# Expert selection by tanh, a small silu ahead of each sine, values stationary, softmax sums from a column of ones, and new orders on all engines

### What does this kernel compute?

```python
# 1. conv attention in each image
f, g, hh = xf @ Wf + bf, xf @ Wg + bg, xf @ Wh + bh          # 128 -> 16 each
attn = softmax(f @ g.T)                                       # 256 x 256
t = gamma * (attn @ hh) @ Wv + bv + xf
# 2. on y = layernorm(t): 8 heads of 16 channels
c = cos(y + theta);  proj = cumprod(c);  proj[0] = prod(c[1:])
ctx = softmax(proj @ proj.T / 4) @ proj                       # per head
x1 = layernorm(y + ctx @ W_comb.T + b) * g1 + be1
ffn = relu((cos(x1[:8]) * cos(phi)) @ W1.T + b1) @ W2.T + b2  # 8 -> 512 -> 128
t = t + layernorm(x1 + ffn) * g2 + be2
# 3. on u = layernorm(t): 32 experts of 32 units, 2 chosen per token
sel = sigmoid(u @ expert_sel.T);  w = sel where among the top 2, else 0
t = t + sum_e w_e * relu(u @ keys_e) @ values_e
```

### Which lines change?

1. **Selection.** POOL's third norm makes half the inverse deviation (variance times 4 under the root), and its rinv is gone. The expert matrix keeps its sign. ScalarE makes SE = tanh(z·rstd), VectorE SG = (SE + 1)·rstd at once; the second pass and the reciprocal are gone.
2. **Sine set.** A new ScalarE step sin_table (9 times) makes one silu of 128x1 ahead of a group of sines. In the built program the table loads on ScalarE are 18 instead of 23: 9 ahead of the silus, 7 ahead of an Exp of attn_pair, one ahead of conv_scores, one at the start. No load stands ahead of tanh any more, whether a sine or an Exp came before it.
3. **Values stationary.** moe_out loads the values as weights and streams HWT: per group 2 products of 256 columns where there were 4 of 128. The result lies turned, so moe_output adds XTT instead of T1, the store writes 128 rows of 1 KB where there were 256 of 512 B, and the host turns the result back.
4. **Softmax sums.** HW gets a column of ones (129 instead of 128 columns); conv_output's product carries the sum, the accumulation leaves ScalarE, and VectorE's reciprocal moves from conv_turn into conv_output, behind the product.
5. **Idle matmuls** (61 instead of 52) write hidden_ps[1] throughout and wait for the last WT copy.
6. **Orders anew** on all five engines. Two lines of the table are shown.

```diff
 "tensor":
-        "ffn_output": (85, 113, 141, 170, 197, 214, 229, 244),
+        "ffn_output": (92, 118, 145, 174, 198, 218, 234, 252),
-        "moe_pair1": (122, 151, 181, 206, 226, 243, 259, 268),
+        "moe_pair1": (126, 157, 189, 208, 231, 253, 265, 277),
...
 PE moe_out
-                    for t in range(TB):
-                        last = mm(moe_ps[:, t * C:(t + 1) * C], HWT[:, k % 4, t * P:(t + 1) * P], val_sb[:, k, :],
-                                  start=(k == 0 and t == 0), stop=(k == EB - 1), skip_group_check=True)
+                    last = mm(moe_ps[:, 0:N], val_sb[:, k, :], HWT[:, k % 4, :], start=(k == 0), stop=(k == EB - 1),
+                              skip_group_check=True)
 ACT conv_scores
-                    last = fn(EA[:, b % 2, t, :], conv_bank(b)[:, t * N:(t + 1) * N], ACT.Exp, bias=nmx[:, b, t:t + 1],
-                              accum_out=den[:, b, t:t + 1])
+                    last = fn(EA[:, b % 2, t, :], conv_bank(b)[:, t * N:(t + 1) * N], ACT.Exp, bias=nmx[:, b, t:t + 1])
 ACT, new
+            def sin_table(i):
+                if i == 0:
+                    act.wait_ge(s_ones_set, 4)
+                fn(turned[:, i:i + 1], minushalf[:, 0:1], ACT.Silu)
 ACT moe_select
-                    last = fn(SE[:, b, t, :], ffn_ps[:, t * E:(t + 1) * E], ACT.Exp, scale=rstd[:, 3, b, t:t + 1])
+                    last = fn(SE[:, b, t, :], ffn_ps[:, t * E:(t + 1) * E], ACT.Tanh, scale=rstd[:, 3, b, t:t + 1])
 DVE moe_select
-                dve.wait_ge(s_u_rinv, b + 1)
...
-                    last = V.tensor_scalar(SE[:, b, t, :], SE[:, b, t, :], 1.0, rinv[:, b, t:t + 1], ALU.add, ALU.mult)
...
-                V.reciprocal(SG[:, b, :, 0:E], SE[:, b]).then_inc(s_sel_s, 1)
+                    last = V.tensor_scalar(SG[:, b, t, 0:E], SE[:, b, t, :], 1.0, rstd[:, 3, b, t:t + 1], ALU.add, ALU.mult)
 DVE conv_output
+                v = conv_bank(b)[:, 0:TB * (C + 1)].rearrange("p (t k) -> p t k", t=TB)
+                V.reciprocal(rden[:, b, :], v[:, :, C]).then_inc(s_crden, 1)
 DVE moe_output
-                V.tensor_tensor(OB[:, b % 2], tb_of(moe_ps[:, 0:TB * C]), T1[:, b], ALU.add).then_inc(s_out_sb, 1)
+                V.tensor_tensor(OB[:, b % 2, :], moe_ps[:, 0:N], XTT[:, b % 4, :], ALU.add).then_inc(s_out_sb, 1)
```

More of the change, by code:

```diff
@@ new lines @@
+        "prep_sel": (2,),
+        "conv_stack": (5, 12, 30, 51, 75, 113, 140, 166),
+        "conv_scores": (8, 16, 35, 54, 89, 117, 144, 170),
+        "conv_turn": (14, 19, 41, 65, 94, 120, 147, 178),
+        "conv_output": (17, 22, 50, 74, 96, 123, 150, 183),
+        "prep_keys": (18, 21),
+        "attn_transpose": (37, 61, 88, 109, 136, 158, 175, 199),
[6 rows of a table added]
+        "attn_turn": (64, 81, 110, 131, 155, 181, 204, 222),
+        "attn_back": (68, 85, 115, 135, 163, 185, 210, 227),
+        "prep_w1": (69,),
@@ new lines @@
+        "attn_combine": (71, 90, 119, 142, 167, 188, 213, 229),
+        "ffn_transpose": (82, 105, 132, 162, 190, 209, 228, 245),
+        "ffn_hidden0": (84, 111, 134, 165, 194, 212, 230, 247),
+        "ffn_hidden1": (87, 114, 141, 171, 196, 215, 232, 249),
+        "ffn_output": (92, 118, 145, 174, 198, 218, 234, 252),
+        "moe_transpose": (97, 125, 153, 182, 205, 224, 240, 257),
+        "moe_select": (100, 128, 156, 184, 207, 226, 242, 259),
+        "moe_pair0": (106, 148, 186, 203, 225, 248, 262, 269),
@@ L84 @@
+        "ffn_hidden1": (43, 63, 84, 108, 129, 142, 154, 161),
+        "moe_transpose": (50, 70, 94, 116, 134, 148, 157, 163),
+        "moe_select": (54, 75, 98, 120, 135, 149, 158, 164),
+        "moe_spread": (57, 83, 105, 125, 143, 156, 162, 165),
     },
     "vector": {
-        "conv_project": (0, 1, 10, 19, 30, 61, 89, 114),
-        "conv_stack": (2, 5, 16, 28, 40, 67, 93, 118),
-        "conv_scores": (3, 7, 18, 32, 46, 68, 96, 122),
+        "conv_project": (0, 1, 9, 17, 27, 57, 75, 105),
@@ new lines @@
+        "attn_transpose": (18, 29, 43, 60, 83, 104, 118, 140),
+        "prep_attn": (20,),
+        "attn_turn": (32, 39, 61, 79, 107, 122, 145, 157),
+        "attn_combine": (34, 46, 66, 87, 113, 129, 149, 160),
+        "ffn_norm": (35, 50, 72, 91, 116, 133, 151, 164),
+        "ffn_angle": (36, 52, 74, 96, 121, 135, 152, 166),
+        "ffn_output": (48, 65, 92, 117, 139, 153, 167, 175),
+        "norm_second": (49, 67, 93, 119, 141, 154, 168, 177),
+        "norm_third": (51, 73, 99, 123, 143, 156, 169, 179),
@@ L113 @@
+        "moe_select": (55, 78, 108, 127, 147, 162, 171, 181),
+        "moe_topk": (56, 82, 109, 131, 148, 163, 173, 182),
[4 rows of a table added]
+        "moe_output": (84, 120, 142, 158, 172, 183, 188, 193),
     },
@@ L732, in _ @@
         def _(act):
-            copy, fn, act_mul = nc.scalar.copy, nc.scalar.activation, nc.scalar.mul
+            copy, fn = nc.scalar.copy, nc.scalar.activation
             act.dma_start(pv_sb[:, :], pv).then_inc(pv_in, 16)
```

172 lines of the change are left out of this document (68 added, 104 removed), and 34 rows, old and new, of the table ORDER.

### Where does the old version spend its time?

How to read it: one execution, slowest core, us unless ns; L and a number is a source line. 1 busy time by engine, 2 the same in 40 slices (tenths; PEclk the granted TensorE clock), 3 DMA queues, 4 the chain that set the end, 5 groups by cost and what they waited for, 6 DMA issues and landing times.

```text
span 207.0 us, 4473 instructions
## 1 busy us (share of the span) xinstructions
PE 185.2 (89%) x1520; PEld 137.8 (67%) x1528; DVE 132.4 (64%) x459; ACT 117.2 (57%) x236; POOL 93.9 (45%) x244
## 2 busy tenths in 40 slices
PE   7999898897888999899889999999979959889994
PEld 3665444556555779677778686877757946776883
DVE  1257877467786889669774878669565641874332
ACT  2146697897897774886399689476634333010000
POOL 6736486855777255666243563653142530120000
PEclk9999999999999999999999999999996996999999
DMA  6980000000000800090029000800920550194600
GB/s 153 360 280 0 5 2 0 5 0 3 0 0 16 195 6 0 6 204 3 2 51 187 5 0 30 182 0 8 203 54 0 135 104 0 29 198 112 136 25 25
DMA packets 8199, 14.09 MB, mean 68 GB/s; under 512 B 1120, under 2 KB 6640, under 8 KB 7152
## 3 DMA queue, kind: packets, MB, share of 16 engines
q1 hardware_dynamic: 7872, 13.65, 27.2%
q10 hardware_dynamic: 304, 0.16, 0.3%
HBM read 12.49 MB, written 1.31 MB: 67 GB/s over the span
## 4 chain that ended last, share of the span: by engine, by line
PE 56%; ACT 11%; DVE 11%; POOL 10%; issue 8%; DMA 2%; SPq 1%; POOLq 0%; DVEq 0%; ACTq 0%
PE hidden_ps L708 13%; PE moe_ps L691 10%; PE sc_ps L595 7%; PE ffn_ps L658 6%; ACT EB_ L787 5%; PE attn_ps L607 3%; POOL rstd L1153 3%; DMA pb_sb<-in_pb 2%; PE hidden_ps L485 2%; PE attn_ps L630 2%; PE conv_ps L563 2%; PE sc_ps L485 1%; PE ffn_ps L649 1%; PE ffn_ps L673 1%; ACT L773 1%
## 5 line engine op out<-in xcount | busy, mean ns | idle before, releaser
L787 ACT ACTIVATE EB_<-sc_ps 128x1024 f32<-128x1024 f32 x32 | 32.8, 1025 | 10.4 <-PE sc_ps L595 10.2
L708 PE MATMUL hidden_ps<-XTT,keys_sb 128*128 128x256 f32 x128 | 36.5, 410 | 0.0
L691 PEld LDWEIGHTS moe_ps<-val_sb,HWT 128*128 128x128 f32 x256 | 33.4, 193 | 2.6 <-issue 0.4
L1102 DVE SCALAR_TENSOR_TENSOR HWT<-hidden_ps,WB 128x512 f32<-128x512 f32 x32 | 22.0, 686 | 19.9 <-PE hidden_ps L708 17.7
L691 PE MATMUL moe_ps<-val_sb,HWT 128*128 128x128 f32 x256 | 34.1, 277 | 0.2 <-DVE HWT L1102 0.2
L708 PEld LDWEIGHTS hidden_ps<-XTT,keys_sb 128*128 128x128 f32 x128 | 22.9, 199 | 5.2 <-issue 1.5
L595 PE MATMUL sc_ps<-HLT 32*128 32x256 f16 x256 | 19.5, 269 | 3.8 <-ACT EB_ L787 3.3
L1151 POOL TENSOR_SCALAR var<-mv 128x2 f32<-128x2 f32 x24 | 5.0, 209 | 37.7 <-DVE mv L872 36.9
L595 PEld LDWEIGHTS sc_ps<-HLT 32*128 32x128 f16 x256 | 10.3, 92 | 11.4 <-issue 8.0
L1153 POOL TENSOR_TENSOR rstd<-var,minushalf 128x2 f32<-128x2 f32 x24 | 16.8, 702 | 2.0
L607 PE MATMUL attn_ps<-EB_,PA 128*32 128x256 f32 x256 | 16.5, 384 | 1.1 <-ACT EB_ L787 0.6
(11 more groups left out here) (178 smaller groups left out, 381.4 us busy)
## 6 DMA issues: line engine op xcount, KB each, us to landing
WB<-w_dram SPq DMA_DIRECT2D x32, 256.0 KB, 4.7
XT<-in_xT SPq DMA_DIRECT2D x8, 128.0 KB, 4.9
out<-OB SPq DMA_DIRECT2D x8, 128.0 KB, 2.0
X<-in_x SPq DMA_DIRECT2D x7, 128.0 KB, 4.8
keys_raw<-in_keys SPq DMA_DIRECT2D x1, 512.0 KB, 5.4
val_sb<-in_values SPq DMA_DIRECT2D x1, 512.0 KB, 6.2
pb_sb<-in_pb SPq DMA_DIRECT2D x1, 464.0 KB, 4.8
w2T_sb<-in_w2T SPq DMA_DIRECT2D x1, 256.0 KB, 4.8
```

The costliest lines, as they stand in the source:

```text
L691: last = mm(moe_ps[:, t * C:(t + 1) * C], HWT[:, k % 4, t * P:(t + 1) * P], val_sb[:, k, :], start=(k == 0 and t == 0), stop=(k == EB - 1) ...
L708: last = mm(hidden_ps[0][:, i * N:(i + 1) * N], keys_sb[:, k * EPB:(k + 1) * EPB, :].rearrange("p e h -> p (e h)"), XTT[:, b % 4, :], star ...
L787: fn(EB_[:, 2 * p:2 * p + 2, :, :].rearrange("p h t n -> p (h t n)"), both_ps[:, :], ACT.Exp, scale=1.0 / math.sqrt(DK)).then_inc(s_prob, 1)
L1102: V.scalar_tensor_tensor(out=HWT[:, half, :].rearrange("p i n -> p (i n)"), in0=hidden_ps[0][:, :], scalar=0.0, in1=WB[:, b % 2, 2 * q:2 * ...
```

### How fast was the old version?

| | |
|---|---|
| median of 3 runs | 207.96 us (207.11 to 209.72) |
| profiled execution | 208.85 us, of which its span 207.0 us |
| busy, share of the span | PE 185.2 us (89%), weight loads 137.8 (67%), DVE 132.4 (64%), ACT 117.2 (57%), POOL 93.9 (45%) |
| mean granted TensorE clock | 0.982 |
| table loads on ScalarE | 23, of 1283 ns each |
| chain that ended last | PE 56%, ACT 11%, DVE 11%, POOL 10%, issue 8% |

### What was predicted before the run?

PE work bounds 66 to 151.75 us, block chains the head and third stage. Head +0.6, middle -0.3 - 0.9, third stage -4.45 - 0.8, last block -0.1: -5.95 us, forecast 202.6 us, range 199.2 to 206.8.

### Did it help?

The edit saved 4.1% of the run time.

The changed kernel takes 199.91 us (median of 4, 199.14 to 200.94) where the kernel before took 208.78 us beside it: ratio 0.9587, interval 0.9498 to 0.9675, faster. Six further executions gave 0.9581 (0.9527 to 0.9635). The profiled execution took 200.5 us, of which its span 198.7. Ratios here leave out executions more than 1.5% above the fastest of their kernel; where many are left out, all of them are told of.

What follows compares the result with a forecast made beforehand.

Steps and rivals of the forecast that it cites:

- Head, +0.6: Up to 66 us, first blocks filling the pipeline: new order costs +0.6 us, between -0.7 and +1.8.
- Values -0.3 and -0.1, softmax sums 0: Value groups 0.02 us shorter: -0.3 us before 151.75 us, -0.1 in the last block; softmax sums cancel in the head.
- Late part up to SE of block 6, -4.45: From 151.75 us: OB wait, low clock, statistics behind HWT and table load improve; SE of block 6 comes 4.45 us earlier.
- From there to the end, -0.9: Behind SE of block 6: moved pair, HWT before statistics and reciprocal give -0.8 us, last block's values -0.1.
- with that wait gone I take full clock from there: Third stage, after the OB wait: keys 0.87 instead of 1.69 us, -0.8 us, and -0.6 for products just ahead.
- that rival: Clock still falls: PE drops to 1.2 GHz twice as before after 151.75 us, giving 204.7 us; chance 0.14.
- Middle, -1.2: From 66 to 151.75 us: values -0.3 us and one removed wait -0.9 us, the work otherwise the same.
- the rival with gains in the middle (199.2): Most of the second stage's idle time goes and the head loses nothing: 199.2 us; chance 0.11.
- the 0.93 us in front of 99.19 us should go with the load: -0.9 us: Middle: PE's 0.93 us wait for SE goes with its table load, -0.9 us, between 0 and -3.7.
- New waits in the middle: Rival: new orders add a wait of 0.5 us at each of eight blocks, 4 us, giving 206.6 us; chance 0.14.
- slower by the head: Rival: block 0's chain to T1 misses one pair at each of four steps, +7.3 us, giving 209.3 us; chance 0.06.
- weight loads exposed: Rival: halving the values' weight loads frees up to 24.7 us of PE, giving about 182 us; chance 0.02.

Runs made afterwards that it cites:

- x2: Kernel before with only the tanh selection and 11 silus, old orders: ratio 0.984 over three executions; median of all twelve 209.75 us against 209.34 before.
- x4: Kernel before with tanh and silus, values stationary and ones column, old orders: ratio 0.9858 over two executions; four others took 209.06 to 211.28 us.
- x5: x4 with the new orders only between conv_stack of block 5 and moe_transpose of block 5: ratio 0.9714, median 202.61 us.
- x6: x4 with the new orders and new idle matmuls only from moe_transpose of block 5 on: ratio 0.9849.
- x11: x4 plus a one-column Exp behind the tanh of blocks 0 to 3, loading the Exp table early: ratio 0.9799, median of all six 205.96 us.
- x1: Kernel before with only the values stationary, old orders: ratio 1.002.
- x3: Kernel before with only the softmax sums from the column of ones, old orders: ratio 0.9978.
- x7: The changed kernel unaltered, measured again against the kernel before: ratio 0.9581, 198.55 to 200.82 us.
- x8: Changed kernel with idle matmuls from moe_transpose of block 6 on laid anew, more of them, none waiting for a WT copy: ratio 0.952, 197.98 to 199.14 us.
- x9: Changed kernel with the selection of before (Exp, rinv, second pass, reciprocal) and no silus, new orders kept: ratio 1.0003.

### Why was the prediction right, and where it was not?

I said 202.6 us, 199.2 to 206.8, faster. It was 199.91 us. The profiled execution gained 8.35 us where I had 5.95: the middle gave 2.9 us more than I took, and a clock fall took 1.6 of that back. So the number lies near the edge of my range, and some of its parts came out by luck. Step by step:

**Head, +0.6: right in its sum, by luck.** Measured +0.51 (conv_stack of block 5 at 66.39 us; +0.4 to +0.9 in the other traces of the new head with tanh), no more than such traces differ. My terms put it on the new order and held the edits to cancel out. But the edits in the old orders lengthen the head by 0.95 to 1.83 us (x2, x4, x5, x6, x11), and the new orders take part of it back. No run splits this further.

**Values -0.3 and -0.1, softmax sums 0: right** in the middle by x1, where a group takes 0.86 us, and by x3. At the end x1 shows +0.39, by the transfer. I had held as fixed what follows the write of WT, 8.58 us; from the WT copy of block 7 to its first HWT the runs show 8.97 us before, 8.40 to 8.81 in the whole of the new orders with tanh and 9.47 to 10.25 in x1, x4, x5 and x11, and none shows why.

**Late part up to SE of block 6, -4.45: right in its sum.** Measured 19.48 to 14.78, -4.70. By pieces of the profiled executions, from moe_transpose of block 5 on (us; x4 and x7 have no fall there):

| piece | I took | before | x4 | x7 | before to x7 |
|---|---|---|---|---|---|
| to moe_select of block 5 | -1.05 | 2.36 | 2.36 | 1.08 | -1.28 |
| to Z2 of block 6 | -0.1 | 8.68 | 7.17 | 7.84 | -0.84 |
| to the end of T1's statistics | -1.7 | 5.22 | 5.22 | 4.25 | -0.97 |
| to SE of block 6 | -1.6 | 2.70 | 1.09 | 1.09 | -1.61 |

The first and the last are right in cause and size: OB in the order, the table load by tanh alone. In the second the fall is gone much as I took it (-1.4; x3 and x4 show -1.25 and -1.51), and the new orders lengthen the piece by 0.67 us, where I had 1.76 - 0.47 = 1.29 for moe_pair2 of block 4. In the third the two HWT out of the way gave 0.97 us and not 1.7. There VectorE now waits for POOL, for T0B and longer for the inverse deviation, which was 0.37 us before. VectorE in the changed kernel:

```profile
158.54 0.61 DVE L888 SCALAR_TENSOR_TENSOR NN<-Z,mv,pb_sb 128x128 f32<-128x128 f32 x2 [0.39 <-POOL T0B L1262]
159.76 0.61 DVE L893 SCALAR_TENSOR_TENSOR T<-NN,rstd,T0B 128x128 f32<-128x128 f32 x2 [0.61 <-POOL rstd L1151]
```

Against my terms the second piece came out some 0.7 us shorter and the third 0.7 longer: that they cancel is luck.

**From there to the end, -0.9: right in its parts at full clock, and then lost to the clock.** To Z2 of block 7 my terms gave -2.64 + 0.89 + 0.35 = -1.40; x7 shows -1.68, the profiled execution -0.10. To WT of block 7 they gave +1.15 - 0.55 = +0.60; measured +0.40, of which the edit of the selection is -0.58 (x2) and the new orders +1.0 (x4 to x7), where HWT now stands between Z2 and the statistics. **The step that failed is "with that wait gone I take full clock from there"**: of two falls one stayed, in four of ten executions by their spans, behind the waits for T1, XTT and SE of block 6. I had named the first two as what speaks for that rival and counted the six idle matmuls as the cover. They were too few: 0.95 us ahead of T1 and 0.25 ahead of XTT stayed open, and with these filled (x8) no long execution came. Which of the gaps counts, no run tells.

**Middle, -1.2: wrong by 2.9 us; the rival with gains in the middle (199.2) was the nearer one.** The step that failed is "the 0.93 us in front of 99.19 us should go with the load: -0.9 us". The wait went, but the load came back at EB, which the sum didn't ask: four of SE's five loads return there in x4 (8 at EB where there were 4). Of "23 become 18" tanh alone gives one in the old orders (22 in x4); the rest is the new order of ScalarE, with 9 groups of sines instead of 11 and one load less at conv_scores and EB each. Nor did I ask what a new order of PE does to the waits before the pairs: 1.6 us before, 2.9 with the edits alone, 0.4 now. I took the idle time of 3.71 us as a bound and one wait of it as the value; 2.57 of it went. The other 1.5 us are PE's busy time, 82.00 to 80.47, which I had held to be the same work; the values are 0.3 to 0.5 of that (x1, x4). About 1.0 us goes with the new orders, with tanh (x5) or without (x9), at the same count of matmuls; by what an order shortens PE's work stays open.

**New waits in the middle, slower by the head, weight loads exposed:** none came. In the slower case my sum also slipped: with 1.83 us a pair, five missed pairs give 211.2 us, and it takes six to pass 212.1.

So edit and order can't be added up. Tanh alone leaves the middle at +0.4, the new orders with the other edits but without tanh (x9) make it 1.1 shorter, all together 4.1.

### What carries over to other kernels?

When an activation function is changed to save a table load, list the loads engine step by engine step and ask where the next user of the other table stands: the load moves to it, and it counts if another engine waits there. Judge such an edit together with the order that it allows; here the edits alone were worth 1.4% in two of six executions and nothing in the others, the orders without tanh nothing, all together 4%. A wait removed from a full stage is only worth something if the next wait doesn't grow, so follow PE's work to the next three or four waits before taking its length as the gain.
